# Second attention of a decoder layer: odd strips take their exponentials from PSUM with a bias, as the even strips do

## What was changed

Odd strips now do what even strips do. `max2` negates the maximum for every strip, `sub2` is gone, and `e2` runs four exponentials of 128 columns from the bank, one for each head with its bias. As the bank is now read by the exponential itself, `s2` waits for the exponential of the odd strip before it writes the next pair, where it waited for that of the even strip and for the subtraction. `e2` of an odd strip waits for the maximum.

```diff
--- before.py
+++ after.py
@@ -594,8 +594,7 @@
                 if half == 0:
                     pe.wait_ge(x_klo, b + 1)
                 if not early:
-                    pe.wait_ge(x_exp, 4 * b + 2 * half - 1)
-                    pe.wait_ge(x_sub, 2 * b + half)
+                    pe.wait_ge(x_exp, 4 * b + 2 * half)
                 for j in (2 * half, 2 * half + 1):
                     mm(bank[j % 2][:].rearrange("p (g s) -> p g s", g=HC), identb[:], maskb[:].unsqueeze(1).broadcast_to([P, HC, P]),
                        start=True, stop=False, skip_group_check=True)
@@ -897,18 +896,12 @@
 
             def e2(b, j, early):
                 n = 4 * b + j
-                if j % 2 == 0:
-                    act.wait_ge(x_mx, n + 1)
-                else:
-                    act.wait_ge(x_sub, 2 * b + j // 2 + 1)
+                act.wait_ge(x_mx, n + 1)
                 if not early:
                     act.wait_ge(x_t, n - 1)
-                if j % 2 == 0:
-                    for g in range(HC):
-                        gs = slice(g * P, (g + 1) * P)
-                        last = A(pr[0][:, gs], bank[0][:, gs], ACT.Exp, bias=rmax[0][:, g:g + 1])
-                else:
-                    last = A(pr[1], sc[1], ACT.Exp)
+                for g in range(HC):
+                    gs = slice(g * P, (g + 1) * P)
+                    last = A(pr[j % 2][:, gs], bank[j % 2][:, gs], ACT.Exp, bias=rmax[j % 2][:, g:g + 1])
                 last.then_inc(x_exp, 1)
 
             def tev2(b, j, early):
@@ -1186,15 +1179,7 @@
             def max2(b, j):
                 n = 4 * b + j
                 dve.wait_ge(x_s, n + 1)
-                V.tensor_reduce(rmax[j % 2][:], four(bank[j % 2][:]), AX.X, ALU.max, negate=(j % 2 == 0)).then_inc(x_mx, 1)
-
-            def sub2(b, j, early):
-                n = 4 * b + j
-                dve.wait_ge(x_mx, n + 1)
-                if not early:
-                    dve.wait_ge(x_exp, n - 1)
-                V.tensor_tensor(out=four(sc[1]), in0=four(bank[1][:]), in1=rmax[1][:].unsqueeze(2).broadcast_to([P, 4, P]),
-                                op=ALU.subtract).then_inc(x_sub, 1)
+                V.tensor_reduce(rmax[j % 2][:], four(bank[j % 2][:]), AX.X, ALU.max, negate=True).then_inc(x_mx, 1)
 
             def q_rest(b, p):
                 dve.wait_ge(x_qhi, b + 1)
@@ -1262,7 +1247,6 @@
                 max2(b, 0)
                 v_rest(b, p)
                 max2(b, 1)
-                sub2(b, 1, first)
                 if not first:
                     p_rest(b - 1, 3)
                 if where >= 2:
@@ -1282,7 +1266,6 @@
                     norm2(b - 1, second)
                 max2(b, 2)
                 max2(b, 3)
-                sub2(b, 3, False)
                 p_rest(b, 1)
                 if not first:
                     oTev(b - 1)
```

## The program it belongs to

```python
qp = q @ Wq.T                       # q: the layer's x after its first norm
kv = latent_kv @ Wkv_expand.T       # latent_kv: ctx_512, 64 channels
k, v = jnp.split(kv, 2, axis=-1)    # 16 heads of 16 channels
scores = jnp.einsum('bhqd,bhkd->bhqk', qh, kh) * inv_sqrt_d
scores = jnp.where(causal, scores, jnp.finfo(scores.dtype).min)
attn = jax.nn.softmax(scores, axis=-1)
out = jnp.einsum('bhqk,bhkd->bhqd', attn, vh)
x = _layernorm(x + out @ Wout.T)
```

## The kernel as it stood

| | before |
|---|---|
| median of 3 runs | 701.7 us (699.98 to 706.34) |
| profiled execution: its own time, its span | 702.68 us, 700.6 us |
| busy over the span: PE, DVE, ACT, POOL | 537.5, 367.8, 277.9, 174.6 us |
| second attention, 201 to 213 us: PE, DVE, ACT, POOL | 11.06, 9.75, 9.79, 5.19 us of 12 |
| granted TensorE clock there, of full speed | 1.00 |
| `sub2` (L1196), x32 | 691 ns each |
| exponential from SBUF, 512 columns (L911), x32 | 622 ns each |

### Profiler output for the unedited kernel

One profiled execution on the slowest core, in us unless ns is written; L12 is line 12 of the kernel. 1 busy time (PEld: TensorE's weight loads), 2 busy tenths in 40 slices (PEclk: granted clock), 3 DMA queues, 4 the chain that ended last, 5 costly groups with the idle time before them and its releaser, 6 DMA issues.

```text
span 700.6 us, 15654 instructions
## 1 busy us (share of the span) xinstructions
PE 537.5 (77%) x5374; PEld 436.3 (62%) x5375; DVE 367.8 (52%) x740; ACT 277.9 (40%) x651; POOL 174.6 (25%) x166
## 2 busy tenths in 40 slices
PE   4766789999999998650007999999999999995440
PEld 4644556666667676540005989899898998985110
DVE  0253847878788787456002444353453534541764
ACT  0012547787887878640002323323233232330022
POOL 1800213535353444203760000000000000001773
PEclk9975669999999999755557999999999999998555
DMA  8910012222222232001221011101111011101353
GB/s 284 352 60 0 1 65 94 95 94 94 92 87 98 80 105 70 24 0 45 104 99 52 17 61 46 60 15 60 60 45 60 15 60 60 45 31 46 99 148 106
DMA packets 41708, 53.07 MB, mean 76 GB/s; under 512 B 3920, under 2 KB 37104, under 8 KB 41424
## 3 DMA queue, kind: packets, MB, share of 16 engines
q1 hardware_dynamic: 38272, 42.07, 18.2%
q0 software_dynamic: 3120, 8.52, 3.9%
q10 hardware_dynamic: 288, 2.10, 0.8%
HBM read 33.80 MB, written 18.87 MB: 75 GB/s over the span
## 4 chain that ended last, share of the span: by engine, by line
PE 55%; DVE 14%; POOL 10%; issue 8%; ACT 8%; DMA 3%; ACTq 0%; SPq 0%; POOLq 0%; DVEq 0%
PE bank L793 6%; PE bank L792 6%; PE bank L791 6%; PE bank L771 6%; PE bank L772 6%; PE bank L775 6%; POOL work L437 4%; POOL x_by_slot L421 4%; DVE rmax L1189 3%; ACT work L909 2%; PE bank L669 2%; PE bank L607 2%; PE bank L457 2%; PE bank L757 2%; PE bank L620 1%
## 5 line engine op out<-in xcount | busy, mean ns | idle before, releaser
L1054 ACT ACTIVATE work<-bank,b1s 128x256 f32<-128x256 f32 x192 | 80.5, 471 | 175.9 <-PE bank L775 175.8
L791 PE MATMUL bank<-w_hi_bf_lo_f,XT 128*128 x384 | 104.7, 273 | 0.0
L792 PE MATMUL bank<-w_hi_bf_lo_f,XT 128*128 x384 | 104.7, 273 | 0.0
L793 PE MATMUL bank<-w_hi_bf_lo_f,XT 128*128 x384 | 104.7, 273 | 0.0
L771 PE MATMUL bank<-stage,w_hi_bf_lo_f 128*128 128x256 bf16 x384 | 96.2, 277 | 4.2 <-DVE stage L1422 4.2
L1422 DVE COPY stage<-bank 128x1024 uint16<-128x1024 uint16 x24 | 16.6, 691 | 154.1 <-PE bank L757 154.1
L772 PE MATMUL bank<-stage,w_hi_bf_lo_f 128*128 128x256 f16 x384 | 96.2, 277 | 0.0
L391 POOL TENSOR_TENSOR w_hi_bf_lo_f<-stage,w_hi_bf_lo_f 128x1024 f32 (+1 forms) x32 | 68.2, 2131 | 98.2 <-ACT w_hi_bf_lo_f L968 98.2
L775 PE MATMUL bank<-stage,w_hi_bf_lo_f 128*128 128x256 bf16 x384 | 74.5, 276 | 0.0
L426 POOL DMA_INDIRECT XT<-y_by_slot,zidx x1 | 1.0, 988 | 280.0 <-DMA y_by_slot<-work 280.0
L1434 DVE TENSOR_TENSOR XT<-work,XT 128x1024 f16<-128x1024 f32 x48 | 58.8, 1225 | 1.7
(11 more groups left out here) (244 smaller groups left out, 1179.9 us busy)
## 6 DMA issues: line engine op xcount, KB each, us to landing
stage<-in_w SPq DMA_DIRECT2D x32, 512.0 KB, 3.3
x_by_slot<-w_hi_bf_lo_f SPq DMA_DIRECT2D x1, 6144.0 KB, 23.2
stage<-x_by_slot SPq DMA_DIRECT2D x24, 256.0 KB, 2.8
y_by_slot<-work SPq DMA_DIRECT2D x24, 256.0 KB, 2.2
XT<-in_xT ACTq DMA_DIRECT2D x2, 1024.0 KB, 6.4
X<-in_x SPq DMA_DIRECT2D x1, 2048.0 KB, 11.5
out_x<-X SPq DMA_DIRECT2D x16, 128.0 KB, 1.8
ctxb<-in_ctxT SPq DMA_DIRECT2D x16, 32.0 KB, 2.8
```

Source lines behind the costliest of these rows:

```text
L791: mm(dst, hi, w[:, 0:D], start=(m == 0), stop=False)
L792: mm(dst, hi, w[:, D:2 * D].bitcast(F16), start=False, stop=False)
L793: last = mm(dst, lo, w[:, 0:D], start=False, stop=(m == IC - 1))
L1054: last = A(e_h[:, m * SW:(m + 1) * SW], bank[m // 2][:, (m % 2) * SW:(m % 2 + 1) * SW], ACT.Gelu, bias=b1s[:, bass.ds(e * IC + m, 1)])
```

## Measured

The edit cost 5.8% of the run time.

| | before | changed |
|---|---|---|
| median | 702.58 us (4 runs, 699.98 to 706.34) | 749.01 us (4 runs, 741.42 to 754.07) |
| ratio to before, 95% interval | | 1.0576 (1.0479 to 1.0673) |
| profiled execution: its own time, its span | 702.68 us, 700.6 us | 752.78 us, 751.0 us |
| busy over the span: PE, DVE, ACT, POOL | 537.5, 367.8, 277.9, 174.6 us | 573.7, 351.7, 294.4, 174.7 us |

The changed kernel is slower by about 6%, and its time lies above the forecast range. The profiled execution is one of its longer ones; the ratio rests on the two shorter ones, 741.42 and 745.25 us.

The account below looks back on a forecast made before the run. The prediction took a ring of waits between engines, none saturated, to bound the second attention. It added 1.3 + 0.16, about 1.46 us a batch, times 16, or 23 us, to 701.7 us: 725 us, range 714 to 738.

Parts of the forecast that it names:

- The bank's release as the cause: Second attention: the next pair of scores waits for the odd strip's exponential, ahead of the transposes in PE's queue.
- The size of the wait: Second attention: ACT's extra time and the later bank release add about 1.46 us a batch, 23 us over 16 batches.
- The first term: Scores of strips 2 and 3: they start about 1.3 us later, so ACT's next work comes 1.3 us later.
- The second: Next batch's strips 0 and 1: extra 0.51 us of exponential, less 0.35 us of ACT idle won, net 0.16 us.
- The clock: Longer pauses in the second attention: a lower granted clock would push the time up; no size given.
- The strongest other side: Second attention: release hidden by other PE work, only DVE's passes count, 0.35 us a batch, 696 us; no separate chance given.

## Looking back

### Why the prediction had the wait right and left out the clock

The main cause: the exponential of strip 1 (the second of a batch's four groups of heads) now holds its PSUM bank, the scores of strips 2 and 3 stand next in TensorE's fixed order, and TensorE idles 1.12 us a batch where it had not waited. At full clock a batch then takes 1.17 us more. Besides, the pauses let the clock fall to half for part of the time, which costs about as much again. With six unneeded matmuls a batch put into the pauses the kernel took 721.4 us, against 701.5 before and 741 to 754 without them.

**The bank's release as the cause: right.** The prediction said that the next scores wait for the odd exponential, and that TensorE's order leaves nothing to put there. The kernel before, with nothing changed but this wait, took 713.0 us instead of 701.5, with 0.63 us of idle ahead of the scores. With the whole change made for strip 1 alone, which keeps the early release in the other half of the batch, the kernel took 737.9 us. With only the odd exponential cut into four pieces (0.28 us longer) and the early release kept, it took 705.0 us.

**The size of the wait: nearly right.** Forecast were 1.3 us for strips 2 and 3 plus 0.16 us for the next batch's first pair, 1.46 us a batch, 23 us in all. At full clock the batch grew from 11.88 to 13.05 us, 1.17 us, and with the clock held up by the fillers the kernel lost 19.9 us in all. The first term holds: from the copy of strip 3's transposes to the copy of strip 1's it was 5.26 us before (206.02 to 211.28) and is 6.48 us with the fillers (206.07 to 212.55), 1.22 us more. The second misses its sign: what is left of the batch went from 6.62 to 6.56 us, 0.06 less. DVE, without its subtraction, gave back a little more than the longer exponential of strip 3 took: with the change made for strip 3 alone a batch took 11.77 us and the kernel 700.5 us, ratio 0.9985 (0.9958 to 1.0011).

**The clock: the step that failed.** The sum multiplied full-clock batches by 16 and left the clock as one sentence without a price, "would push up". But the idle that it had itself worked out, over 1 us in each batch, is what brought the clock down. In the profiled execution the granted clock was 1.00 in four of eleven whole batches and 0.70 to 0.79 in the seven others, which took 15.3 to 16.8 us instead of 13.05. In one of them it fell from 2.4 to 1.2 GHz right behind a pause in which TensorE was busy 0.07 us of 1, and stayed down for about 10 us of dense work. That fillers in the pauses keep the clock at 1.00 and take the time to 721.4 us shows it as a cause and not a companion. By this run the clock is worth 22 us against the two shorter runs (mean 743.3 us) and 31 us against the longer profiled one. The mean granted clock over the whole execution says the same: 0.862 before, 0.831 and 0.825 in the two shorter runs of the changed kernel, 0.814 in the profiled one, and 0.863 with the fillers.

A part of this lies at the start of the second attention, where all the kernels run at 0.50 at first. The clock came back at 105 us before, at about 121 us in the changed kernel and at about 107 us with the fillers.

The Trainium skill, "TensorE: Matmul & The Clock Gate", section "HAM oscillation — how this bites in real kernels", describes such a case: waits between stretches of matmuls make the clock gate throttle again, so that the next stretch starts cold. Its waits are for transfers and take about 3 to 5 us each. The trace agrees that waits bring the clock down, with batches of 13.0 and of 16.2 us side by side in one run, but here a pause of 1.12 us in a batch was enough.

**The strongest other side: refuted.** It held that the release stays hidden and only the freed DVE time counts, 696 us. The release isn't hidden, as the 713.0 us with only the wait moved show. Even for strip 3 alone, where the longer exponential costs nothing net, the freed DVE time made no measurable difference (700.5 us).

**What stays open.** Each of the eleven batches has the same pause of 1.12 us, yet the clock fell behind one and not behind the one before, and it stayed down about 10 us or about 3 us. What decides that was not tested further. So it isn't known how many batches of the two shorter runs ran at the low clock, nor why the runs of the changed kernel spread by 13 us (741 to 754) where those with fillers spread by 1 us. Of the 11.5 us with only the wait moved, sixteen batches at 0.45 us explain 7.2 us. In its trace the first batch, at a clock that came back 13 us later than before, took 5.5 us more, and why it came back later stays open.

### What to carry to other kernels

Before a pass between PSUM and its reader is removed, look at who waits for the bank: a copy or subtraction to SBUF also releases it, and the next writer may stand in a queue that can't step over it. A first estimate of the price is the new reader's end minus the writer's old start in the timeline, not the difference of the two passes' durations. Here that gave 1.28 us for the change, and the half batch grew by 1.22; with only the wait moved it gave 0.77, of which 0.45 was left at the end of the batch, as another engine's idle took up the rest. If the sum says that TensorE will stand still for about a microsecond in every round, price the lower clock for part of the rounds too, and test it with idle matmuls into a free bank; here 6 of them a batch gave back 22 us.

### What the runs showed that was not expected

- A pause of 0.63 us in every batch left the clock at 1.00 in all batches once it was up. With a pause of 1.12 us in every batch it fell to half in seven of eleven batches, and with strip 1 alone changed in five of eleven. Once down it stayed down about 10 us in four of the seven, though TensorE was busy all through.
- In the kernel with the odd exponential in four pieces, an exponential of 128 columns took 370 ns from PSUM with a bias for each partition, and 301 ns from SBUF without one (medians); four in a row took 1.14 and 0.91 us, and one of 512 columns takes 0.63 us in the kernel before. The Trainium skill, "ScalarE: Activation LUTs", section "What ACT_TABLE_LOAD costs", puts about 93 ns on such a bias operand; the 69 ns here are somewhat less, and source and bias changed together.
- A longer instruction on an engine with idle time still cost 0.28 us a batch, the full growth of one of its two pieces of work: DVE waited 0.28 us for ACT's next work, and the maxima of strips 2 and 3 stand behind that wait in DVE's order.
